# Attention with a routed feed-forward on one core: V's first piece copied between two normalisations

**Profile.** The page is one execution under the profiler, slowest core; times in us unless marked ns, Lnnn a source line. Parts: engine busy times, 40 slices in busy tenths (PEclk is TensorE's granted clock), DMA queues, the critical chain, the costliest instruction groups (busy, mean ns, idle before and its releaser), DMA issues. The chain is left out here.

```text
span 1602.0 us, 44990 instructions
## 1 busy us (share of the span) xinstructions
PE 1500.4 (94%) x14149; PEld 1290.9 (81%) x14150; DVE 1225.9 (77%) x5089; ACT 1013.5 (63%) x3145; POOL 363.4 (23%) x507
## 2 busy tenths in 40 slices
PE   7899999999999999999999999999999999779787
PEld 7788888888888888888888888888888888646554
DVE  5778888888888888888888888888888888644433
ACT  4676667666666677667666776666666766424443
POOL 3111112222111221112222222211212111225555
PEclk9999999999999999999999999999999999977997
DMA  8543000000000000000000000000000000034431
GB/s 271 120 143 109 27 20 27 27 27 24 23 27 27 21 27 24 24 27 27 27 27 27 20 27 27 27 21 27 27 27 21 27 15 12 21 114 136 150 115 25
DMA packets 70405, 77.77 MB, mean 49 GB/s; under 512 B 11351, under 2 KB 64221, under 8 KB 70369
## 3 DMA queue, kind: packets, MB, share of 16 engines
q1 hardware_dynamic: 62546, 60.37, 13.0%
q0 software_dynamic: 7680, 16.93, 2.9%
q10 hardware_dynamic: 144, 0.03, 0.0%
HBM read 47.61 MB, written 33.88 MB: 51 GB/s over the span
## 5 line engine op out<-in xcount | busy, mean ns | idle before, releaser
L788 ACT ACTIVATE Sm<-Sm,mneg 128x128 f32<-128x128 f32 (+1 forms) x1024 | 453.1, 455 | 155.6 <-DVE mneg L1084 155.6
L781 ACT ACTIVATE PT<-psR 128x512 f32<-128x512 f32 x384 | 201.6, 598 | 180.8 <-PE psR L628 176.7
L1084 DVE CUSTOM_DVE_ANT_0 Sm<-psS,MK 128x128 f32<-128x128 f32 (+1 forms) x1024 | 303.8, 353 | 8.2 <-PE psS L583 5.6
L583 PE MATMUL psS<-KT,QT 64*128 64x128 f32 (+1 forms) x2048 | 260.5, 359 | 41.7 <-DVE V L763 38.7
L583 PEld LDWEIGHTS psS<-KT,QT 64*128 64x128 f32 x2048 | 151.3, 187 | 73.0 <-DVE V L763 38.8
L788 ACT ACTIVATION_READ_ACCUMULATOR Sm<-Sm,mneg 128x1 f32 x1024 | 203.8, 199 | 0.0
L649 PE MATMUL psO<-PT,V 128*64 128x256 f32 (+1 forms) x2048 | 195.7, 333 | 0.3 <-DVE OT_lo L1104 0.3
L1099 DVE SCALAR_TENSOR_TENSOR Sm<-Sm,halve,rinv 128x512 f32<-128x512 f32 x256 | 191.3, 747 | 0.0
L1090 DVE RECIPROCAL rinv<-rsum 128x4 f32<-128x4 f32 x256 | 44.5, 174 | 189.9 <-ACT Sm L788 183.0
L649 PEld LDWEIGHTS psO<-PT,V 128*64 128x64 f32 x2048 | 127.3, 137 | 46.5 <-issue 0.6
L628 PEld LDWEIGHTS psR<-ident,Sm 64*128 64x128 f32 x3072 | 144.8, 139 | 21.4 <-DVE Sm L1099 2.7
(11 more groups left out here) (156 smaller groups left out, 3124.0 us busy)
## 6 DMA issues: line engine op xcount, KB each, us to landing
lists<-pad SPq DMA_DIRECT2D x8, 1560.0 KB, 10.3
XS<-lists SPq DMA_DIRECT2D x48, 260.0 KB
x_in<-in_x SPq DMA_DIRECT2D x32, 256.0 KB, 3.2
ctx_in<-in_ctx SPq DMA_DIRECT2D x32, 256.0 KB, 2.7
xr<-in_x SPq DMA_DIRECT2D x32, 256.0 KB, 2.6
W2R<-in_L_ffn_weights SPq DMA_DIRECT2D x1, 2048.0 KB
out<-Y,tok POOLq DMA_INDIRECT x96
W2R<-in_L_xattn_Wv SPq DMA_DIRECT2D x2, 512.0 KB, 9.4
```

Source lines behind the costliest of these rows:

```text
L583: last = nc.tensor.matmul(psS[:, 2 * i + side, o:o + (it + 1) * P], QT[rows, p, it * P:(it + 1) * P], KT[rows, p, 0:(it + 1) * P], start=T ...
L781: nc.scalar.activation(PT[:, s % 2, 512 * k:512 * k + 512], psR[:, k, :], ACT.Copy).then_inc(s_pt, 1)
L788: nc.scalar.activation(v, v, ACT.Exp, bias=mneg[:, s % 2, k:k + 1], scale=-1.0, accum_out=rsum[:, s % 2, k:k + 1]).then_inc(s_exp, 1)
L1084: nc.vector.tensor_tensor_reduce(out=Sm[:, 2 * (s % 2) + i, side, cols], in0=psS[:, 2 * i + side, cols], in1=MK[:, cols], scale=-SCALE, sc ...
```

**Timings so far.**

| what | before |
|---|---|
| measured, median of 3 runs | 1602.56 us (1598.7 to 1603.59) |
| the profiled execution, its time | 1603.72 us |
| its span | 1602.0 us |
| TensorE matmul busy | 1500.4 us (94%) |
| VectorE busy | 1225.9 us (77%) |
| ScalarE busy | 1013.5 us (63%) |
| GpSimd busy | 363.4 us (23%) |
| TensorE waiting at the second piece of K in the first batch, for the low part of Wk | 1.8 us, once |

**Computes.**

```python
# x, ctx: (32, 256, 256) f32; Wq, Wk, Wv: (256, 1024); 16 heads of 64
qh, kh, vh = split_heads(layernorm(x) @ Wq), split_heads(ctx @ Wk), split_heads(ctx @ Wv)
dots = einsum('bhid,bhjd->bhij', qh, kh) * 64 ** -0.5
dots = where(mask | causal, -finfo.max, dots)
x = x + einsum('bhij,bhjd->bhid', softmax(dots), vh) @ Wo + bo      # heads merged before Wo
# feed-forward: each token goes to the one expert of 32 with the largest logit
xf = layernorm(x)
e = argmax(xf @ router_w.T + router_b)
x = x + relu(relu(xf @ w1[e] + b1[e]) @ w2[e] + b2[e])
```

**Patch.** In the third step of every batch VectorE's copy of v0 moves from behind the second normalisation, the index search, the mask and the expert numbers to the place between the first and the second normalisation. In the start-up, the low part of Wk's columns 256 to 1023 is computed ahead of the four masks and not between them, and v0's copy moves between the two first normalisations. In the first batch alone, ScalarE does the second step's first exponentials behind the copies of the transposed probabilities and not ahead of them.

```diff
@@ ScalarE, iteration
-                    if s in (1, 2):
+                    if s == 2 or (s == 1 and prev):
                         exp(0, 0)
                     probs_out(b, s, len(here))
...
                     if s == 1:
+                        if not prev:
+                            exp(0, 0)
                         exp(0, 1)
                         exp(1, 0)
                         exp(1, 1)
@@ VectorE, iteration, s == 2
                         norm(0)
                         read("lg")
                         route(prev, b - 1, largest)
+                        read("v0")
                         norm(1)
                         route(prev, b - 1, where_largest)
                         if nxt:
                             mask_of(b + 1)
                         route(prev, b - 1, expert_ids)
-                        read("v0")
                         route(prev, b - 1, one_hot)
                         lo_o(b, 1)
@@ VectorE, start-up
             lo_part("ka")
             lo_part("qb")
+            lo_part("kb")
             masked(0, 0, 0, 0)
             masked(0, 0, 0, 1)
-            lo_part("kb")
             masked(0, 0, 1, 0)
             masked(0, 0, 1, 1)
             stats1(1)
             apply1(1)
             normalised(0, 0, 0)
+            dve_read("v0", 0, FIRST_BANK["v0"])
             normalised(0, 0, 1)
-            dve_read("v0", 0, FIRST_BANK["v0"])
             dve_read("v1", 0, FIRST_BANK["v1"])
```

**After the run.** New time over old: 0.9709, so faster.

| what | before | after |
|---|---|---|
| measured, median of 8 runs each | 1600.41 us (1598.7 to 1603.59) | 1554.03 us (1551.68 to 1557.25) |
| ratio, 95% interval | | 0.9709 (0.9697 to 0.9722) |
| the profiled execution, its time and span | 1603.72, 1602.0 us | 1554.1, 1552.4 us |
| TensorE matmul busy | 1500.4 us (94%) | 1487.8 us (96%) |

The kernel is 46.4 us faster (1600.41 - 1554.03). 1556 us was forecast, with 1549 to 1573 as the range.

The account below looks back on a forecast made before the run. TensorE, busy 94% of the span, was taken to set the pace. Removing its stop for V's copy gives 42 us over about 30 batches, plus 5 us in batch 0: 47 us less, 1556 us, range 1549 to 1573.

Parts of the forecast that it names:

- one of order only: Fourth step's scores: V's first piece is finished about 747.38, its copy starts 749.65, behind normalisation, index search and mask.
- The feared case: VectorE, stopped by TensorE's fourth piece, brings the second normalisation over 2 us later: 1612 us; chance of slower 0.02.
- 1.40 us: Fourth step's score halves: 2.33 us with the stop, 0.93 without; 1.40 us a batch, about 30 times, 42 us.
- nothing later in VectorE's step would move: Third step of each batch: VectorE's later work stays in place, since only the order changed.
- 5 us of "about 6": Batch 0: V's copy stop up to 2.3 us, twice, and most of a 1.8 us low-part wait; 5 us counted.
- the sum: Whole kernel: 42 us from the batches and 5 us from batch 0, 47 us less, 1556 us.

**Why the prediction was right.**

**The main cause.** TensorE is the engine that sets the pace (94% busy before), and in each batch it stood still in one place: between the two halves of the scores that open the fourth step it waited for VectorE's copy of V's first piece, which frees a bank of psR. The copy was late only because VectorE, which works its list in order, had the second normalisation, the index search and the mask ahead of it; the piece itself lay ready 2.3 us earlier. Put ahead of the second normalisation, the copy ends before TensorE asks. TensorE's wait for it fell from 38.7 us (32 times) to 2.4 us (twice), and the period of a batch from 42.58 to 41.26 us. With this move alone, start-up as before, the kernel took 1556.31 us beside 1598.06 before (ratio 0.9736, 0.9701 to 0.977): 41.8 us less, where the whole change brought 46.4. The Trainium skill, in "Perfetto Trace Analysis" (section Optimization Strategies), says to optimize the engines that block the critical path when the matmul engine sits waiting for others. This case agrees, and shows that the blocking engine need not do less work: VectorE is busy for 1225.9 us before and 1228.8 after.

**That it is the copy's end that counts.** The prediction argued that the stop was one of order only. A kernel with the copy right behind the second normalisation, ahead of the index search and mask, tests this: there the copy ends 0.93 us earlier than before, which is not yet early enough. It took 1568.26 us (ratio 0.9812, 0.9784 to 0.9839), its period fell by 0.94 us, and TensorE went on 0.06 us after the copy's end. A half dose gave its share and no more, so no other wait stood between the old end of the stop and that point.

**The second normalisation had the slack.** The prediction had it end 0.6 us later, and TensorE need it only behind both halves of the first scores and eight transposes. In the trace after it ended at 718.57, and the scores that TensorE began at 718.94, behind those transposes, ran as one group without a stop. The feared case, VectorE held up by TensorE ahead of that normalisation, did not come: the copy began 0.41 us behind the start of the router's maximum (716.20 to 716.61), as the second normalisation had done before (747.01 to 747.44, 0.43 us). It was close, for the piece was ready only 0.04 us before the copy began.

**The size per batch.** Forecast were 1.40 us, from 2.33 us with the stop less 0.93 us without. At the stop itself this came true: the two halves took 0.93 us. But the period fell by 1.32 us only, which makes 39.6 and not 42 us over 30 batches. What failed is the sentence that nothing later in VectorE's step would move. The kernel before, VectorE and then TensorE, behind the rows that the prediction used:

```profile
747.01 0.29 DVE L954 MAX8 mx<-lg 128x8 f32<-128x32 f32 x2 [0.25 <-DVE lg L771]
...
749.58 0.16 DVE L965 CAST eid<-ix 128x2 f32<-128x2 uint32 x1
...
750.38 0.68 DVE L1104 TENSOR_TENSOR OT_lo<-psO,OT_hi 128x512 fp32r<-128x512 f32 x1
```

```profile
751.95 0.69 PE L628 MATMUL psR<-ident,Sm 64*128 64x64 f32 x16
752.56 1.52 PE L649 MATMUL psO<-PT,V 128*64 128x256 f32 x16
```

The copy of V had stood between two small router operations of which the second needs the first's result: the expert numbers, then the one-hot code. Back to back, the second starts 0.19 us after the first (719.34 to 719.53), where the copy had started 0.07 us after it (749.58 to 749.65) and hid the hand-over. So the low part of the head outputs now starts 3.48 us behind the router's maximum (716.20 to 719.68) instead of 3.37 (747.01 to 750.38), 0.11 us later. TensorE's products with V wait for it. Before, it was done at 751.06, 1.50 us ahead of them; TensorE now arrives 1.40 us earlier, which leaves about 0.1 us of that slack. The hand-over takes 0.05 of it (the low part ends at 720.36, the products begin at 720.41), and the 0.11 us are too much. The products begin 0.69 us after the last transposes began (719.72 to 720.41) instead of 0.61. Computing the low part ahead of the one-hot code in the changed kernel took this out again: 0.61 us, and a period of 41.20 us. That kernel took 1548.04 us, a ratio of 0.9673 (0.9646 to 0.97) beside the changed kernel's 0.9709 (0.9697 to 0.9722). This is about 6 us, of which 30 shorter periods explain 2; the rest is unexplained.

**The start-up.** 5 us of "about 6" were forecast here: the stop for V's copy, counted as 2.3 us twice, and the 1.8 us wait for the low part of Wk. The start-up changes alone, with the loop as before, took 1593.36 us (ratio 0.9973, 0.9954 to 0.9991): 4.7 us less. The total is near, but it is made up otherwise, and that is luck. TensorE's largest stops in the start-up and the first batch, before and (last row) after:

```profile
28.45 0.70 PE L583 MATMUL psS<-KT,QT 64*128 64x256 f32 x4 [2.34 <-DVE V L763]
...
49.12 0.74 PE L513 MATMUL psR<-Wv_hi,CT_hi 128*128 128x512 f32 x2 [2.80 <-ACT PT L781]
...
67.58 1.23 PE L583 MATMUL psS<-KT,QT 64*128 64x256 f32 x4 [1.78 <-DVE V L763]
```

```profile
47.05 0.51 PE L513 MATMUL psR<-XT_hi,Wq_hi 128*128 128x256 f32 x2 [0.74 <-DVE V L763]
```

- The 2.34 us stop for V's copy came once, and it did not go: it became one of 1.75 and one of 0.65 us, because the second piece's copy is now the one that comes late.
- The stop in the first batch's fourth step was 1.78 us. It is gone, but by the move in the loop: with the start-up changes alone it stays, at 1.77 us.
- The wait for the low part of Wk, 1.8 us, is gone, and TensorE begins the scores behind it 2.0 us earlier (23.61 instead of 25.62).
- The move of ScalarE's exponentials, to which the sum gave no term, brought the rest. TensorE's wait of 2.80 us for ScalarE's copy of the transposed probabilities (49.12) became one of 0.74 us for VectorE's copy of V (47.05). From the first batch's first scores to those of its third step it is 3.4 us shorter (14.69 to 11.30 us); about 0.8 us of it is lost again one step later, at a wait of 1.31 us instead of 0.42.

No run has one of these three edits alone; the division is read from the traces. The 4.7 us and the 1.78 us stop make about 6.5 us where 5 were counted, and this offsets most of the 2.4 us that the batches fell short of their 42. So the closeness of the sum, 47 us against 46.4, is in part luck, while the mechanism of the batches is shown.

**What the traces overstate.** Up to the second batch's fourth step the two profiled executions differ by 10.5 us, more than the edits are worth there (4.7 us in the runs, and the stop of 1.78). Part of that is TensorE's clock. The views by stretch from 20 to 70 us, before and after (us, TensorE busy, granted clock, DMA share, GB/s), are:

```profile
20.00:70.00 50.00, 40.49 (x330) 0.87 0.57 160
```

```profile
20.00:70.00 50.00, 44.66 (x428) 1.00 0.72 186
```

The execution before ran three stretches at the lower of the clock's two levels, 1.2 GHz: after the 2.34 us stop (granted clock 0.50 from 32 to 36 us), after the 2.80 us wait (0.68 from 49 to 53) and after the 1.78 us stop (0.64 from 68 to 72). In the first, a group of two products of 256 columns began 0.43 us after the one before it; where the clock was 2.4 GHz this was 0.24 us, as the timeline of after shows:

```profile
35.02 0.63 PE L513 MATMUL psR<-XT_lo,Wq_hi 128*128 128x256 f32 x2
35.45 0.63 PE L513 MATMUL psR<-XT_hi,Wq_lo 128*128 128x256 f32 x2
```

```profile
31.33 0.40 PE L513 MATMUL psR<-XT_lo,Wq_hi 128*128 128x256 f32 x2
31.57 0.40 PE L513 MATMUL psR<-XT_hi,Wq_lo 128*128 128x256 f32 x2
```

The first stretch is not the change's doing. The kernel with the loop's move alone has the same code and the same stop there as before, and kept a clock of 1.00; the kernel with the start-up changes alone has the changed kernel's code, and its clock fell to 0.50 from 28 to 32 us. From the start-up's scores to the first batch's, the same code took 16.22 us in the execution before and 13.53 with the loop's move alone. The third came in the execution before alone: with the start-up changes alone the same stop, 1.77 us, was followed by a clock of 1.00 (63 to 72 us). The second stretch is another matter. A lower clock followed the wait of 2.8 us in the profiled executions of all three kernels that have it (0.68 over 4 us before, 0.64 with the loop's move alone, 0.57 with the copy right behind the second normalisation), and in none of the three without it (1.00 from 40 to 60 us), so the move of the exponentials seems to save clock as well as the wait. The Trainium skill, in "TensorE: Matmul & The Clock Gate" (section Wait — 56ns, not 53.3ns?), states that back-to-back matmuls start N ÷ 1.2 GHz apart while the array is cold and N ÷ 2.4 GHz plus about 2.5 ns once warm. Worked out from that page, two of 256 columns would be an estimated 0.43 us cold and 0.22 us warm; this trace agrees for the slow stretch and shows 0.24 for the fast one.

**What to carry to other kernels.**

Where an engine works a fixed list, ask of each copy that frees a buffer two things: when its input was ready, and who waits for its end; a copy that sits behind work with slack is worth moving ahead of it, even though nothing gets shorter. Before taking a long operation out from between two small dependent ones, look for the hand-over that it hid, and put other independent work there. Size such a gain from the period of a steady batch, not from the difference of two spans, since the start-up's share of that difference can be clock. When a stop is taken out, look at what the engine waits for next: here 1.50 us of slack behind the stop were just about used up by the gain.

**What the runs showed that was not expected.**

- The same start-up code met different clocks: 1.00 in the changed kernel's profiled execution and 0.93 in that of the kernel with the start-up changes alone, from 20 to 70 us.
- The expert block, the same in all kernels, took 189.4 us in the profiled execution of before, 189.05 in that of after, 184.84 with the loop's move alone (1552.6 less 1367.76), and 184.38 with the copy right behind the second normalisation (1565.0 less 1380.62). It spreads by 5 us over the six profiled kernels, as much as the whole start-up change is worth; what sets it was not looked into.
